# VectorE's side work of the first attention cut into short bits between the single maxima, with two temporaries in buffers of their own and masks kept once

## The diff under test

In VectorE's generators further yields are put in, which give 1 where the old ones give nothing. The new class Side runs a piece up to the first of these as before; what is left of the piece is taken bit by bit, one after each probe, and whatever is still left when the next piece is due is done then. All other engines' generators have the old yields alone, so their programs stay in the order that they had. The temporaries to and tmp, so far parts of t1, get buffers of their own, since bits of other work can now fall between the uses of t1. The masks cmaskT and smaskT are kept once and not four times over, and the matmul that adds them reads them with a repeated dimension. No instruction of the computation is added or left out.

```diff
@@ -118,7 +118,7 @@
     cm = np.where((k[None] // 16 == p[:, None] // 16) & (k[None] > p[:, None]), NEG, 0.0)
     c["cmask"] = cm.astype(bf)
-    c["cmaskT"] = np.tile(cm.T, (1, 4)).astype(bf)
+    c["cmaskT"] = np.ascontiguousarray(cm.T).astype(bf)
     k = np.arange(256)
     dl = 128 + p[:, None] - k[None]
@@ -127,7 +127,7 @@
     late = np.where((late >= 0) & (late <= 64), 0.0, NEG)
     early = np.where(p[:, None] <= q64[None], 0.0, NEG)
-    c["smaskT"] = np.stack([np.tile(np.concatenate([t, late], 1), (1, 4)) for t in (early, late)], 1).astype(bf)
+    c["smaskT"] = np.stack([np.concatenate([t, late], 1) for t in (early, late)], 1).astype(bf)
     c["identb"] = np.eye(128).astype(bf)
     kr = np.zeros((2, 51, 8, 512), np.float32)
@@ -455,9 +455,9 @@
             identb = sb("identb", [128, 128], BF16)
             cmask = sb("cmask", [128, 128], BF16)
-            cmaskT = sb("cmaskT", [128, 512], BF16)
+            cmaskT = sb("cmaskT", [128, 128], BF16)
             smask = sb("smask", [128, 192], BF16)
-            smaskT = sb("smaskT", [128, 2, 512], BF16)
+            smaskT = sb("smaskT", [128, 2, 128], BF16)
             tok = sb("tok", [128, 32], U32)
             Q6 = sb("Q6", [128, 32, 512], BF16)
@@ -498,9 +498,9 @@
             OT = sb("OT", [128, 3, 512])
             zz = sb("zz", [128, 16])
-            to = t1[:, 256:384]
+            to = sb("to", [128, 128])
             oT = sb("oT", [128, 2, 128])
-            tmp = t1[:, 0:256]
+            tmp = sb("tmp", [128, 256])
             pe, dve, act, c_in = sig("a_tensor"), sig("a_vector"), sig("a_scalar"), sig("a_inputs")
             c_s, c_kv, c_kr, c_out = sig("a_split"), sig("a_kv"), sig("a_kr"), sig("a_out")
@@ -543,6 +543,22 @@
                         + [(1, range(g, g + (2 if i else 4))) for g in range(0, 4, 2 if i else 4)])
 
+            class Side:
+
+
+                def __init__(self, gens):
+                    self.gens, self.open = gens, False
+
+                def bit(self):
+                    if self.open:
+                        self.open = next(self.gens, None) is not None
+
+                def piece(self):
+                    while self.open:
+                        self.bit()
+                    self.open = True
+                    self.bit()
+
             def steps(prepare, compressed, probe, shift, moved, score, times, fold, turn, project, close):
                 def both(*gens):
@@ -558,14 +574,16 @@
                             due.append((s + 3, close, b))
 
-                due, first, ended, ran = [], 0, 0, 0
+                due, first, ended, ran, side = [], 0, 0, 0, Side(iter(()))
                 for _ in both(prepare(0), compressed(0, 0)):
                     pass
...
                     b, u = divmod(s, 32)
                     if u == 0 and b < 8:
-                        gens = both(compressed(b, 1), compressed(b, 2), compressed(b, 3),
-                                    *((prepare(b + 1), compressed(b + 1, 0)) if b < 7 else ()))
+                        while side.open:
+                            side.bit()
+                        side = Side(both(compressed(b, 1), compressed(b, 2), compressed(b, 3),
+                                         *((prepare(b + 1), compressed(b + 1, 0)) if b < 7 else ())))
                         ran = 0
                     work = []
@@ -581,11 +599,13 @@
                     ran += parts
                     looks = [(probe, b, u, *look) for look in probes(u // 8)] if b < 8 else []
-                    order = [(k / parts, next, gens, None) for k in range(parts)]
+                    order = [(k / parts, side.piece) for k in range(parts)]
                     for each in (work, looks):
                         order += [((k + 0.5) / len(each), *w) for k, w in enumerate(each)]
                     for w in sorted(order, key=lambda w: w[0]):
                         w[1](*w[2:])
+                        if w[1] is probe:
+                            side.bit()
                     for w in [w for w in due if w[0] <= s]:
                         due.remove(w)
@@ -860,7 +880,7 @@
                         mm_ = e.matmul(p[:, :], K6[0:rows, y, kind, hh, 128 * kt:128 * kt + 128],
                                        Q6[0:rows, 4 * hh:4 * hh + 4, 128 * i:128 * i + 128], start=True, stop=not masked)
-                        mk = smaskT[:, 0, :] if kind else cmaskT[:]
+                        mk = smaskT[:, 0, :] if kind else cmaskT[:, :]
                     else:
                         masked, mk = True, smaskT[:, 1, :]
@@ -869,7 +889,8 @@
                                      Q6[0:rows, 4 * hh:4 * hh + 4, k0 + 64:k0 + 128], start=(x == 0), stop=False)
                     if masked:
-                        mm_ = e.matmul(p[:, :], identb[:], mk, start=False, stop=True)
+                        mm_ = e.matmul(p.rearrange("p (g a) -> p g a", g=4), identb[:],
+                                       mk.unsqueeze(1).to_broadcast([128, 4, 128]), start=False, stop=True)
                     mm_.then_inc(pe.sem, pe.mark(("exp", n, q4)))
                     if hh == 7 and kind == 1:
@@ -1033,6 +1054,21 @@
                     e.tensor_copy(dst[2], rest).then_inc(dve.sem, dve.mark(step))
 
+                def split3_bits(dst, src, rest, step):
+
+                    chain(e, dve)
+                    e.tensor_copy(dst[0], src).then_inc(dve.sem, dve.tick())
+                    chain(e, dve)
+                    e.tensor_tensor(rest, src, dst[0], ALU.subtract).then_inc(dve.sem, dve.tick())
+                    yield 1
+                    chain(e, dve)
+                    e.tensor_copy(dst[1], rest).then_inc(dve.sem, dve.tick())
+                    chain(e, dve)
+                    e.tensor_tensor(rest, rest, dst[1], ALU.subtract).then_inc(dve.sem, dve.tick())
+                    yield 1
+                    chain(e, dve)
+                    e.tensor_copy(dst[2], rest).then_inc(dve.sem, dve.mark(step))
+
                 def prepare(b):
                     y = b % 2
@@ -1041,7 +1077,9 @@
                     yield
                     e.wait_ge(c_mb[y].sem, c_mb[y].at(("mod", b)))
-                    dve_normalise(e, act, dve, b, X, h, mb)
+                    dve_normalise(e, act, dve, b, X, h, mb, (0, 1))
+                    yield 1
+                    dve_normalise(e, act, dve, b, X, h, mb, (2, 3))
                     yield
                     yield
@@ -1055,30 +1093,34 @@
                     e.tensor_copy(kv[:].rearrange("p (t c) -> p t c", t=16), p.rearrange("p (c t) -> p t c", t=16)
                                   ).then_inc(dve.sem, dve.mark(("kv", b)))
+                    yield 1
                     chain(e, dve)
                     e.tensor_tensor(rq[0:64, :], p[0:64, :], rot[0:64, 0, :], ALU.mult).then_inc(dve.sem, dve.mark(("k", b)))
...
                     e.tensor_tensor(t1[0:64, :], RM.of(("ksw", b))[0:64, :], rot[0:64, 1, :], ALU.mult
                                     ).then_inc(dve.sem, dve.mark(("ksw", b)))
+                    yield 1
                     chain(e, dve)
                     e.tensor_tensor(rq[0:64, :], rq[0:64, :], t1[0:64, :], ALU.add).then_inc(dve.sem, dve.tick())
...
                     if b:
                         e.wait_ge(c_s.sem, c_s.at(("s", b - 1)))
-                    split3([qsp[0:64, s, 2, :] for s in range(3)], rq[0:64, :], t1[0:64, :], ("ks", b))
+                    yield from split3_bits([qsp[0:64, s, 2, :] for s in range(3)], rq[0:64, :], t1[0:64, :], ("ks", b))
                     yield
                     for x in range(2):
...
                         e.tensor_tensor(rq[:], RM.of(("q", b, x))[:, :], rot[:, 0, :], ALU.mult
                                         ).then_inc(dve.sem, dve.mark(("q", b, x)))
+                        yield 1
                         e.wait_ge(pe.sem, pe.at(("qsw", b, x)))
                         e.tensor_tensor(t1[:], RM.of(("qsw", b, x))[:, :], rot[:, 1, :], ALU.mult
                                         ).then_inc(dve.sem, dve.mark(("qsw", b, x)))
+                        yield 1
                         chain(e, dve)
                         e.tensor_tensor(rq[:], rq[:], t1[:], ALU.add).then_inc(dve.sem, dve.tick())
                         yield
-                        split3([qsp[:, s, x, :] for s in range(3)], rq[:], t1[:], ("qs", b, x))
+                        yield from split3_bits([qsp[:, s, x, :] for s in range(3)], rq[:], t1[:], ("qs", b, x))
                         yield
                     yield
@@ -1135,13 +1178,17 @@
                         if q4 == 1:
                             yield
+                        elif q4 == 2:
+                            yield 1
                     yield
                     e.wait_ge(pe.sem, pe.at(("im", b, i)))
...
                                     maskc[:, i, 1:33].unsqueeze(1).to_broadcast([128, 8, 32]), ALU.add
                                     ).then_inc(dve.sem, dve.mark(("im", b, i)))
```

(14 more changed lines are left out.)

## The computation

```python
B, S, DIM = 8, 512, 256; HEADS, KV_HEADS, DH, G = 32, 8, 8, 4; CBLK, SBLK, NSEL, WIN = 16, 16, 8, 64
q, k, v = ...                                            # of h @ w_qkv
ck = relu((blocks of k + k_pos) @ k_cw1 + k_cb1) @ k_cw2 + k_cb2   # cv likewise; 32 blocks and one memory slot
csim = einsum('bhgnd,bhjd->bhgnj', q, ck) * SCALE, masked by cmask
c_out = softmax(csim) @ cv
imp = softmax(csim[..., 1:].mean(axis=2))
sel_vals, sel_idx = top_k(imp, NSEL)                     # the 8 best blocks of each query
f_out = softmax(rope(q) . rope(k) over selected blocks + own block) @ v
s_out = softmax(rope(q) . rope(k) over the sliding window of 64) @ v
out = gates[..., 0:1] * c_out + gates[..., 1:2] * f_out + gates[..., 2:3] * s_out
return out @ w_out
```

## The kernel as it stood

| | us |
|---|---|
| time, median of 3 runs | 5682.16 |
| lowest and highest of them | 5676.04, 5692.43 |
| time of the profiled execution | 5687.42 |
| its span in the profile | 5685.6 |
| PE busy | 4525.3 (80%) |
| DVE busy | 3131.8 (55%) |
| ACT busy | 1931.1 (34%) |

### Profiler output for the unedited kernel

The page is one execution under the profiler, slowest core; times in us unless marked ns, Lnnn a source line. Parts: engine busy times, 40 slices in busy tenths (PEclk is TensorE's granted clock), DMA queues, the critical chain, the costliest instruction groups (busy, mean ns, idle before and its releaser), DMA issues.

```text
span 5685.6 us, 70548 instructions
## 1 busy us (share of the span) xinstructions
PE 4525.3 (80%) x24322; PEld 2695.5 (47%) x24322; DVE 3131.8 (55%) x7197; ACT 1931.1 (34%) x4453; POOL 2107.4 (37%) x1896
## 2 busy tenths in 40 slices
PE   4587878787878778499885888898888889858895
PEld 2444444344444444277552444444444444437774
DVE  6666666666666667455753455545555554542223
ACT  0133333333334233232222444444444444431111
POOL 4100000000000000143303577767676777757885
PEclk6688888888888889799997999999999999989998
DMA  3211111111111110476204111111111110117888
GB/s 90 22 27 25 24 26 23 26 27 23 28 33 16 32 14 12 120 210 177 68 19 151 29 48 23 41 31 36 45 30 34 33 44 23 35 55 197 207 203 217
DMA packets 332124, 358.94 MB, mean 63 GB/s; under 512 B 177198, under 2 KB 257734, under 8 KB 330902
## 3 DMA queue, kind: packets, MB, share of 16 engines
q1 hardware_dynamic: 280888, 276.81, 19.0%
q0 software_dynamic: 47984, 76.34, 6.7%
q10 hardware_dynamic: 2898, 1.27, 0.1%
HBM read 212.64 MB, written 81.89 MB: 52 GB/s over the span
## 4 chain that ended last, share of the span: by engine, by line
PE 56%; DVE 24%; DMA 5%; issue 4%; ACT 4%; POOL 4%; SPq 2%; ACTq 0%; DVEq 0%; POOLq 0%
PE PS L2093 5%; PE PS L2046 5%; PE PS L2061 5%; DVE a_mm L1208 4%; PE PS L2103 4%; PE PS L893 4%; PE PS L833 4%; PE PS L2076 4%; DMA e_xg<-hrow,e_mt 3%; PE PS L1553 2%; PE PS L700 2%; PE PS L2468 2%; ACT d_ef L2144 2%; PE PS L861 2%; DVE d_t L2259 2%
## 5 line engine op out<-in xcount | busy, mean ns | idle before, releaser
L2331 POOL TENSOR_SCALAR d_ef<-d_ef,d_zr 128x128 f32<-128x128 f32 (+3 forms) x1024 | 1098.2, 1088 | 255.9 <-DVE d_zr L2275 252.2
L1208 DVE TENSOR_REDUCE a_mm<-PS 128x2 f32<-128x384 f32 (+4 forms) x1152 | 685.1, 613 | 600.6 <-PE PS L836 330.3
L1424 POOL DMA_INDIRECT bc_big<-brow,bc_ids x126 | 119.7, 950 | 2364.8 <-DMA brow<-bc_hb 2225.1
L997 ACT ACTIVATE a_PT<-PS 128x512 f32<-128x512 f32 x896 | 519.5, 599 | 832.9 <-PE PS L872 516.1
L833 PE MATMUL PS<-a_K,a_Q 96*128 96x192 bf16 (+4 forms) x2048 | 535.6, 303 | 259.2 <-DVE a_mm L1208 202.8
L2144 ACT ACTIVATE d_ef<-PS,d_nm 128x128 f32<-128x128 f32 (+3 forms) x1024 | 529.8, 526 | 491.1 <-DVE d_zr L2275 446.6
L2266 DVE TENSOR_REDUCE d_nm<-PS 128x2 f32<-128x768 f32 (+3 forms) x512 | 419.7, 820 | 495.7 <-PE PS L2064 481.6
L2061 PE MATMUL PS<-d_k,d_q 64*128 64x128 f32 (+3 forms) x2048 | 431.4, 499 | 160.4 <-ACT d_ef L2144 81.9
L833 PEld LDWEIGHTS PS<-a_K,a_Q 80*128 80x128 bf16 (+1 forms) x2048 | 217.3, 107 | 619.5 <-DVE a_mm L1208 363.5
L2076 PE MATMUL PS<-ident,d_ef 128*128 128x128 f32 x2560 | 373.0, 282 | 49.1 <-DVE d_tf L2284 24.9
L2093 PE MATMUL PS<-d_tf,d_vt 128*64 128x512 f32 x1280 | 336.8, 660 | 65.3 <-ACT d_tf L2155 64.4
(11 more groups left out here) (344 smaller groups left out, 8031.1 us busy)
## 6 DMA issues: line engine op xcount, KB each, us to landing
e_we<-in_exp SPq DMA_DIRECT2D x79, 768.0 KB, 5.3
d_q<-d_rr SPq DMA_DIRECT2D x512, 64.0 KB, 2.0
bc_big<-in_exp SPq DMA_DIRECT2D x63, 384.0 KB, 4.3
d_k<-d_rr SPq DMA_DIRECT2D x256, 64.0 KB, 2.0
yrow<-bc_ob SPq DMA_DIRECT2D x63, 256.0 KB, 4.6
a_Q<-scr SPq DMA_DIRECT2D x384, 32.0 KB
scr<-a_qsp SPq DMA_DIRECT2D x24, 384.0 KB, 3.0
acc<-d_zero POOLq DMA_DIRECT2D x2, 4352.0 KB, 37.5
```

The lines of the kernel that those rows point to most:

```text
L997: e.activation(PT[:, 4 * (n % 2) + q4, :], RS.of(("exp", n, q4))[:, :], ACT.Exp, scale=S0).then_inc(act.sem, act.mark(("exp", n, q4)))
L1208: e.tensor_reduce(mm[:, i % 2, kind, c:c + len(gs)], RP.of(("top", b, u, kind, gs[0]))[:, 0:len(gs) * n].rearrange("p (g k) -> p g k", g=l ...
L2331: e.tensor_scalar(ef[:, n % 7, r, 0:nk], ef[:, n % 7, r, 0:nk], zr[:, n % 7, r:r + 1], None, ALU.mult).then_inc(pool_.sem, pool_.mark(("p" ...
```

## Measured

Slower: a run takes 1.8% more time than it did.

The changed kernel took 5782.49 us (5777.39 to 5788.15), the kernel before 5681.10 us in the same comparison: ratio 1.0175, 95% interval 1.0164 to 1.0186, which is 101 us slower.

The account below looks back on a forecast made before the run. In the first attention neither TensorE nor VectorE was taken as full: they hold each other up through the two PSUM banks of the maxima. Terms -100 + 34 - 20 gave -86 us, so 5596 us, between 5520 and 5672.

Parts of the forecast that it names:

- Masks and buffers cost nothing: The mask read with a repeated dimension and the new buffers in the first attention: costed at nothing.
- Shorter bits save half of TensorE's 203 us on maxima: First attention: a bank is held up about 1.3 us, no longer by a whole piece; 100 us of TensorE's waits saved.
- The waits on the chosen blocks and the compressed scores grow by a third, 34 us: First attention: pieces end later, just before their users, so TensorE's waits of 58 and 44 us grow by 34 us.
- The clock rises by 0.01 and gives 20 us: First attention: fewer gaps may raise the granted clock from 0.85; about 1800 us of TensorE's work lose about 20 us.
- The strongest way to a slower kernel: Delayed side pieces set each step's end: those two waits double, maxima's fall only 50 us; about 5735 us; any slowdown 0.10.

## Looking back

### Why the prediction was wrong

The forecast was 5596 us, faster by 1.5%; the change made the kernel 101 us slower (5782 against 5681, ratio 1.0175).

**The main cause.** The operations that choose the blocks (imn, eight MAX8, eight match-and-replace, selb) were spread behind single maxima. VectorE runs them in program order, so each bit of them but a piece's first now waits until TensorE has delivered the scores of the maximum ahead of it. TensorE then stands for the result. With only the two groups of the choice and the compressed scores put back as whole pieces, and all else of the change kept, the kernel took 5670.3 us against 5689.9, 0.33% faster than before (ratio 0.9967, 0.9956 to 0.9979). With the choice alone put back, so that only the scores and the rest are in bits, the ratio was 1.0007; with the scores alone put back, 1.0124. So of about 118 us that both groups cost, the choice of blocks has about 89 (1.57% of 5681) and the compressed scores 23 (0.40%). The compressed scores come to so little only as a sum over the tiles: in the first tile of a sequence either group in bits costs about 6 us (57.0 us with both whole, 63.2 with the scores in bits, 63.4 with the choice in bits), and in the second the scores in bits give 2.2 us back (67.1 against 69.4) while the choice in bits costs 3.7 more (73.0).

The timeline of VectorE in the first tile of the fourth sequence shows it. Start us, us, line, operation, and in brackets the idle time ahead. The kernel before:

```profile
975.07 0.41 DVE L1140 TENSOR_TENSOR a_im<-PS,a_maskc 128x256 f32<-128x256 f32 x1
975.52 1.25 DVE L1144 TENSOR_REDUCE a_z<-a_cs 128x32 f32<-128x1056 f32 x1
...
977.98 0.68 DVE L1208 TENSOR_REDUCE a_mm<-PS 128x4 f32<-128x512 f32 x1
...
981.13 0.84 DVE L1163 MAX8 a_m<-a_imn 128x8 f32<-128x32 f32 x8
984.21 0.69 DVE L1208 TENSOR_REDUCE a_mm<-PS 128x4 f32<-128x512 f32 x1 [2.23 <-PE PS L836]
```

The kernel after, the same operations:

```profile
1013.92 0.41 DVE L1185 TENSOR_TENSOR a_im<-PS,a_maskc 128x256 f32<-128x256 f32 x1
1015.42 0.69 DVE L1265 TENSOR_REDUCE a_mm<-PS 128x4 f32<-128x512 f32 x1 [1.08 <-PE PS L856]
1016.14 1.25 DVE L1190 TENSOR_REDUCE a_z<-a_cs 128x32 f32<-128x1056 f32 x1
...
1026.63 0.69 DVE L1265 TENSOR_REDUCE a_mm<-PS 128x4 f32<-128x512 f32 x1 [5.97 <-PE PS L856]
1027.24 0.41 DVE L1207 TENSOR_TENSOR a_imn<-a_im,a_z 128x256 f32<-128x256 f32 x1
1027.69 0.85 DVE L1214 MAX8 a_m<-a_imn 128x8 f32<-128x32 f32 x8
```

Before, imn and MAX8 were done before VectorE idled 2.2 us for the next maximum. After, it idles 6.0 us with them still to do: idle time that side work used to fill, or did not disturb, now delays it. A part of the 6.0 us comes back to VectorE from the delay itself, since the scores that it stands for lie behind TensorE's wait for a_eC below. In the same manner VectorE stands 1.1 us before the reduction over cs, of 1.25 us, which before ran in that gap. The Trainium skill, PSUM — Partial Sum Buffer, section "Engine vs sequencer instructions", calls VectorE's queue strict FIFO; the trace agrees, since imn starts only after the 5.97 us.

TensorE at the two places that take these results. Before:

```profile
981.07 1.09 PE L800 MATMUL PS<-ident,a_eC 128*128 128x128 f32 x8 [2.43 <-ACT a_eC L972]
...
987.91 0.27 PE L809 MATMUL PS<-a_identb,a_selb 128*128 128x128 bf16 x2 [0.43 <-DVE a_selb L1174]
```

After:

```profile
1021.10 1.97 PE L820 MATMUL PS<-ident,a_eC 128*128 128x128 f32 x8 [3.94 <-ACT a_eC L993]
...
1032.14 0.27 PE L829 MATMUL PS<-a_identb,a_selb 128*128 128x128 bf16 x2 [2.31 <-DVE a_selb L1229]
```

TensorE waits 1.5 and 1.9 us longer here. The first of the two goes by way of ScalarE, which makes a_eC after the exponential of im2 and stands for im2: 163.6 us over the attention before, 184.7 after. Over the attention its wait on a_selb grew from 58 to 124 us, on a_eC from 42 to 56, on the exponentials of the attention itself (a_PT) from 6 to 30, while the wait on maxima fell from 203 to 130.

**Point by point.**

- Masks and buffers cost nothing: right. With only these changed the ratio was 0.9998 (0.9988 to 1.0008), and a mask matmul takes 404 ns, 403 before.
- Shorter bits save half of TensorE's 203 us on maxima: the mechanism is there, the term was too large. 73 us went, not 100. It was taken as a saving in time, though, and much of it only moved to another wait of the same engine.
- The waits on the chosen blocks and the compressed scores grow by a third, 34 us: this is the step that failed. The wait on the compressed scores did not move (44 and 45 us); that on the blocks more than doubled, by 67 us; and the waits on exponentials (a_eC +14 us, a_PT +25 us) weren't in the sum. The forecast had TensorE idle 66 us less in all; over the same 10143 matmuls it idled 51 us more. The forecast gave no working for the third. It left out that a bit behind a maximum also inherits the wait for that maximum's scores, 728 us in all after the change and 601 us before, the largest idle time of VectorE in the phase.
- The clock rises by 0.01 and gives 20 us: the sign was wrong. In the stretch from 430 to 2110 us it fell from 0.85 to 0.83. Of the 97.5 us by which the same 10143 matmuls take longer from start to end, 46.7 are busy time: about half of the loss, and no wait shows it. The forecast read the clock of 0.93 from a last stretch (2110 to 2300 us) that it called free of maxima; 129 reductions of maxima run in it in the kernel before, so it was no sign of what fewer waits on maxima do. TensorE's work up to 2300 us is 1743 us and not 1800, which changes that term by less than 1 us.
- The strongest way to a slower kernel, as it was given, was right in kind: the delayed pieces set the end of the steps, since TensorE takes their results at unchanged places. It priced this at 5735 us, without the clock, and gave all slower outcomes together a chance of 0.10; the kernel took 5782 us.

**What the sizes depend on.** In the first tile of a sequence there are two maxima a step, one every 3.6 us in the kernel before (16 in 58.2 us), and in the second tile one every 2.1 us (32 in 68.2 us); the first is where most was lost. That the distance of the maxima sets the size is argued from this and was not tested by itself. Run whole in that tile alone, the change took 5715.1 us, ratio 1.0047, and that tile 56.4 us instead of 66.0; the second tile, with four maxima a step, stayed at 72.7 us (68.2 before). In the third tile, whose side work is the preparation of the next sequence, bits help a little whether the choice is whole or not: in the mean of seven sequences it took 79.7 us with the choice whole and 80.3 with the choice in bits, and 81.0 in the kernel before. With the choice in bits, the preparation in bits or whole made no difference to the whole time that these runs resolve (1.0175 and 1.0178): with it whole the third tile took 81.2 us in the mean, 0.9 us more, but the second tile 72.6 us, 0.8 us less. A kernel with the first tile alone and the choice both whole wasn't tried.

### What to carry to other kernels

Before side work is spread between the operations of an in-order engine, look at what those operations wait for: a bit behind an operation that waits for its input gets that wait added, and whoever needs the bit's result gets it too. Divide only pieces whose result is needed late, as the preparation of the next sequence here (0.33% faster with it and the end of the compressed branch in bits), and run pieces that another engine stands for as one, ahead of the wait. A shorter wait of one kind is a saving only if the waits of the same engine on the moved work are added up with it, and its busy time at its new clock.

### What the runs showed of the hardware

About half of the loss went with a lower granted clock: the same 10143 matmuls were busy for 1665.3 us at clock 0.83, and for 1618.6 at 0.85. The share isn't fixed. With the preparation whole and the choice and scores in bits, where the time was the same (ratio 1.0178), TensorE was busy for 1646.2 us of 2154.6 at 0.84, so 27.6 of 96.9 us. In the kernel after, TensorE's clock falls to its lower level, 1.2 of 2.4 GHz, within the 3.94 us wait for a_eC, which ends at 1021.1 us, and again at 1032.9 us, just behind the 2.31 us wait for a_selb. Windows of the kernel after over these places, the clock is the third number from the right:

```profile
1019.30:1026.10 6.80, 5.00 (x23) 2.59 (x24) 1.33 (x4) 3.19 (x7) 0.00 (x0) 0.50 0.00 0
...
1032.90:1039.80 6.90, 6.90 (x34) 4.01 (x34) 0.69 (x1) 1.57 (x3) 0.00 (x0) 0.51 0.01 2
```

Eight transposes took 1.97 us there and 1.09 us in the kernel before, where the wait was 2.43 us and no fall followed at this place. At the second place the clock fell in the kernel before too (0.51 from 990.50 to 993.95 us), though the wait for a_selb, up to 987.9 us, was only 0.43 us and TensorE was busy for 3.06 of the 3.50 us ahead of the fall. So a long wait is not the only thing that comes ahead of a fall. The Trainium skill, TensorE: Matmul & The Clock Gate, section "What's actually happening", says that activity releases the throttle and that there are two states, of 1.2 and 2.4 GHz; the trace agrees on the two states, with 0.50 and 1.00 in the windows. From this one would expect that an engine that stands more also runs slower for a while. The first of the two places here agrees; the fall behind a wait of 0.43 us does not show it.

The clock did not follow the sum of idle time. In the first tile of the fourth sequence TensorE idled 11.3 us at clock 0.94 in the kernel before, and with the choice in bits and the scores whole 12.5 us (63.41 - 50.92) at 0.87: 1.2 us more idle time went with 4.0 us more busy time. With the preparation and the end of the compressed branch whole, and the choice and the scores in bits, it idled 16.1 us (66.58 - 50.49), also at 0.87. The kernel before shows two values by itself, 56.5 us at 0.97 in four of its seven such tiles, and 58.0 to 58.2 us at 0.94 in three. What brings the clock down in these tiles the runs don't settle.

A mask of 128 columns read four times over by a repeated dimension went through TensorE as fast as 512 columns laid out in full: 404 and 403 ns for a matmul, and 397 and 398 ns with the other mask.
